# Two linear graph layers with their 72 inner steps written out in place of a loop of 12 bodies

## The edit

In both layers the inner loop over bodies, which was a loop on the engine with a register as its counter, becomes a loop of the program that writes the kernel: 12 bodies of 6 steps are written out one behind the other, with `b` a constant. This holds for SyncE, VectorE, TensorE and ScalarE. The loop over rounds `r` stays a loop on the engine.

```diff
@@ first_layer, steps @@
                         step(r, 0, 0, True, False, False, True, None)
                         step(r, 0, 1, True, True, False, True, None)
-                        with eng.Fori(0, NBODY) as b:
+                        for b in range(NBODY):
                             for k in range(6):
                                 step(r, b * 3 + (1 + k // 2), k % 2, True, True, True, True, (b, k // 3, k % 3))
```

## What the kernel has to compute

```python
h = jnp.maximum(_layernorm(x, axis=-1), 0.0)
# the two linear layers, i = 0 and 1
h_self = h @ W1[i] + b1[i]
h_nb = h @ W0[i] + b0[i]
agg = jax.ops.segment_sum(h_nb[edge_src], edge_dst, num_segments=n)
h = jnp.concatenate([h_self, agg], axis=-1) @ W2[i] + b2[i]
h = h / jnp.std(h, axis=-1, ddof=1, keepdims=True)
...
x = x + h
# then one gated layer over the edges
messages = _gelu(edge_input @ mW1 + mb1) @ mW2 + mb2
gates = jax.nn.sigmoid(_gelu(edge_input @ gW1 + gb1) @ gW2 + gb2)
aggregated = jax.ops.segment_sum(messages * gates, dst, num_segments=x.shape[0])
```

## Baseline

| | before |
|---|---|
| median of 3 runs | 7229.49 us (7229.26 to 7231.48) |
| profiled execution: its time, its span | 7221.46 us, 7219.5 us |
| instructions | 140400 |
| TensorE busy | 6379.0 us (88%) |
| VectorE busy | 3798.9 us (53%) |
| ScalarE busy | 2504.0 us (35%) |
| GpSimd busy | 4908.8 us (68%) |
| instruction queues (q8, q14) | 154 and 210 packets, 2.52 and 1.72 MB |

### One profiled run, no edit

One profiled execution on the slowest core, in us unless ns is written; L12 is line 12 of the kernel. 1 busy time (PEld: TensorE's weight loads), 2 busy tenths in 40 slices (PEclk: granted clock), 3 DMA queues, 4 the chain that ended last, 5 costly groups with the idle time before them and its releaser, 6 DMA issues.

```text
span 7219.5 us, 140400 instructions
## 1 busy us (share of the span) xinstructions
PE 6379.0 (88%) x37124; PEld 5527.4 (77%) x37125; DVE 3798.9 (53%) x14355; ACT 2504.0 (35%) x4837; POOL 4908.8 (68%) x4962
## 2 busy tenths in 40 slices
PE   1099999999988998987999999999999999999998
PEld 1088888888876766666888888888888888888887
DVE  7557787777622222224555555555555555555554
ACT  3056666666511111112233333333233323333333
POOL 1237777777447766656777777777777777777776
PEclk8569999999879999995555555555555555555555
DMA  4256565656578887873333333333333333333332
GB/s 152 87 161 216 212 217 212 216 209 216 181 244 277 284 278 267 272 242 90 94 95 94 94 94 94 94 94 94 94 94 94 94 95 94 94 94 94 94 94 79
DMA packets 497100, 1082.33 MB, mean 150 GB/s; under 512 B 263914, under 2 KB 356211, under 8 KB 457891
## 3 DMA queue, kind: packets, MB, share of 16 engines
q1 hardware_dynamic: 212030, 593.86, 23.3%
q0 software_dynamic: 211632, 454.72, 23.0%
q10 hardware_dynamic: 73074, 29.50, 1.5%
HBM read 778.73 MB, written 302.12 MB: 150 GB/s over the span
## 4 chain that ended last, share of the span: by engine, by line
POOL 41%; issue 13%; POOLq 0%; DMA 0%; PE 0%; DVE 0%; DVEq 0%; ACT 0%; SPq 0%; ACTq 0%
POOL g_got L1908 41%; POOLq L1904 0%; POOLq L180 0%; DMA g_idx<-idx_dram 0%; PE g_seg L2011 0%; DMA g_got<-rows_p,g_idx 0%; DMA g_x_row<-x_mid 0%; DMA out<-g_row 0%; DVEq L1917 0%; ACT L2035 0%; POOLq L1880 0%; DVE g_sums L1920 0%; SPq L429 0%; DVE g_row L2094 0%; PE g_node L1983 0%
## 5 line engine op out<-in xcount | busy, mean ns | idle before, releaser
L1908 POOL DMA_INDIRECT g_got<-rows_p,g_idx x3125 | 2958.0, 947 | 1021.8 <-issue 1021.8
L2001 PE MATMUL g_edge<-w_edge,g_attr 32*128 32x192 f32 (+2 forms) x7500 | 2360.1, 500 | 30.8 <-DMA g_attr<-in_edge_t 30.8
L2001 PEld LDWEIGHTS g_edge<-w_edge,g_attr 32*128 32x128 f32 x7500 | 2044.8, 327 | 98.2 <-issue 74.6
L2011 PEld LDWEIGHTS g_seg<-g_hot,g_msg 128*97 128x97 f32 x6250 | 1067.1, 280 | 571.4 <-DVE g_sums L1920 347.0
L2101 DVE TENSOR_TENSOR g_got<-g_got,g_edge 128x960 f32<-128x960 f32 x625 | 721.5, 1154 | 1440.9 <-DMA g_got<-rows_p,g_idx 1434.7
L2011 PE MATMUL g_seg<-g_hot,g_msg 128*97 128x32 f32 x6250 | 1143.0, 350 | 265.1 <-DVE g_sums L1920 254.6
L2046 ACT ACTIVATE g_got<-g_got 128x480 f32<-128x480 f32 x625 | 376.6, 603 | 2723.0 <-DVE g_got L2101 2723.0
L916 POOL DMA_INDIRECT a_z_got<-g_rows,a_z_src x816 | 969.8, 1189 | 304.7 <-issue 223.2
L882 ACT ACTIVATE blk<-a_build 128x784 bf16<-128x784 f32 x1184 | 966.5, 823 | 469.5 <-PE a_build L877 466.7
L1267 PE MATMUL a_y<-g,blk 128*128 128x288 bf16 x7252 | 1073.9, 287 | 0.2 <-ACT blk L882 0.2
L1715 PE MATMUL b_y<-g,blk 128*128 128x288 bf16 x7252 | 1007.4, 290 | 15.0 <-DMA blk<-blocks_a 15.0
(11 more groups left out here) (273 smaller groups left out, 4671.1 us busy)
## 6 DMA issues: line engine op xcount, KB each, us to landing
blocks_a<-blk SPq DMA_DIRECT2D x148, 1568.0 KB
blk<-blocks_a SPq DMA_DIRECT2D x148, 1568.0 KB
g_got<-rows_p,g_idx POOLq DMA_INDIRECT x3125
g_attr<-in_edge_t SPq DMA_DIRECT2D x625, 80.0 KB
g_rows<-g SPq DMA_DIRECT2D x38, 360.0 KB
a_z_got<-g_rows,a_z_src POOLq DMA_INDIRECT x816
b_z_got<-g_rows,b_z_src POOLq DMA_INDIRECT x816
y_rows<-t_own SPq DMA_DIRECT2D x38, 240.0 KB
```

Of the source, the lines that this page charges most:

```text
L1908: pool.indirect_dma_start(got[:, k, t * pitch:t * pitch + width], None, table, bass.IndirectOffsetOnAxis(idx[:, at:at + 1], axis=0))\
L2001: i = pe.matmul(p_edge[:, RING3[k], a:b], edge[:, k, t * P:(t + 1) * P], w_edge[:, a - first:b - first], start=True, stop=True)
L2011: i = pe.matmul(p_seg[:, 0:WIN], msg[:, k, t, :], hot[:, k, t, :], start=t == 0, stop=t == TPC - 1)
```

## Timing with the edit

The kernel now needs 0.85% less time.

The change took the kernel from 7230.07 us (median of 4 runs, 7229.26 to 7231.48) to 7169.49 us (4 runs, 7165.78 to 7171.10). The ratio is 0.9915, 95% interval 0.9898 to 0.9932: 49 to 74 us less, 60.6 us by the medians. The profiled execution of after took 7170.88 us with a span of 7169.1 us. That of before was with 7221.46 us some 9 us under its median, so the two traces differ by 50.4 us, not by 60.6.

What follows compares the result with a forecast made beforehand. It took TensorE to bound both layers: 35.8 us of gaps, 13 us of slow matmuls and about 15 us of the second layer make 64 us of 7229.5, so 7165 us, range 7135 to 7198.

Steps and rivals of the forecast that it cites:

- Eleven gaps, 35.8 us, are the loop's returns, and they go: First layer: TensorE's 11 waits for VectorE's one-hots, 35.8 us in all, come from the loop's return and vanish.
- VectorE is late with the next pair of one-hots, and TensorE stands 3.43 us at each: Loop returns, first layer: VectorE delivers its next one-hots late, so TensorE stands idle 3.43 us each time.
- An engine that jumps back has nothing queued: Loop returns: an engine jumping back has no work queued, the reason given for the 3.43 us gaps.
- Slow matmuls behind the gaps, 13 us: First layer: TensorE's matmuls run slow after each gap, 1.2 us per return, 11 times, 13 us saved.
- About 15 us of the second layer: Second layer: TensorE's wait for VectorE's one-hots, 14.2 us over 10 times, counted as about 15 us saved.
- The giving back through a wait for gathered rows: Second layer: a closed TensorE gap may return as a wait for GpSimd's gathered rows; no size given.
- The way to the other side, code that comes too late in a straight run: Straight code, 72 steps per engine: late code adds gaps every two steps, some 75 us, 7305 us; slower by over 0.2%: 0.06.
- Register sums do not matter: Semaphore values: fewer register sums are needed, but the engines doing them are ahead; no gain was counted.

Runs made afterwards that it cites:

- the kernel meant to do so: Against before: 12 bodies written out on all engines inside a loop of one pass, its register added to the body's number; 7165.16 us, ratio 0.9918.

## Afterwards

### Why the prediction was right, and where a step of it was wrong

The prediction was 7165 us, 64 us less than before, with a range of 7135 to 7198. Measured: 7169.49 us, 60.6 us less. By its steps:

- **Main cause, as measured.** TensorE's own return in the first layer. Its branch took 3.6 us, eleven times, because the body of 2520 instructions is too long for a cheap jump back: with a body of 1500 instructions, in the second layer, the branch took 0.2 us and the queue that brings in TensorE's code moved 7 packets in the whole layer; when that body was doubled, with half as many returns, the branch took 4.0 us and the queue moved 83. Writing out TensorE alone shortened the first layer by 32.3 of the 49.5 us that the whole change brought there; writing out VectorE as well brought it to 46.6, and VectorE alone gave 1.0. The Trainium skill, Runtime: NRT & Kernel Launch, section Instruction fetch mechanics, states a store of 2048 instructions for TensorE and two blocks of 256 for the others, read ahead in sequence, and a fetch before work goes on when a jump's target is not in it; the traces agree for TensorE, with 0.2 us at 1500 and 3.6 to 4.0 us at 2520 and 2998 instructions.
- **Eleven gaps, 35.8 us, are the loop's returns, and they go.** Right but for the count. The 35.8 us hold ten returns (33.3 us) and one wait of 2.6 us ahead of the loop, which stays; the gap of the eleventh return, 3.0 us, stood in another line. The eleven gaps were 36.3 us, and TensorE's idle time in the first layer fell by 35.7. That the two sums nearly agree is luck.
- **"VectorE is late with the next pair of one-hots, and TensorE stands 3.43 us at each."** This step failed for the first layer. VectorE's one-hots were there 2.1 us before TensorE began (1451.64 against 1453.74 us); TensorE's own branch lasted 3.7 us. With VectorE alone written out the first layer lost 1.0 us of 1473.4 and the eleven gaps stayed, 36.3 us, now named "issue". The wait had been put down to the last semaphore to arrive, while TensorE was still in its own branch. VectorE's return is real, 2.8 us from branch to next register operation, but hidden behind TensorE's; it costs 1.6 us a return only once TensorE's is gone. In the second layer VectorE was indeed late: it stood 7.0 us at a return, and TensorE's wait for its one-hots there, 15.7 us in 11 times, is gone after the change.
- **"An engine that jumps back has nothing queued."** Too general. In the second layer TensorE's return cost 0.3 us and ScalarE's 0.2, with their matmuls and activations going on.
- **Slow matmuls behind the gaps, 13 us.** Right: TensorE's busy time in the first layer fell by 13.8 us for the same work. Behind a gap of 1.6 us, with TensorE alone written out, the matmuls ran at their normal time.
- **About 15 us of the second layer.** Mis-sized: it gave 7.6. TensorE's idle time fell by 13.1 us, but its busy time grew by 5.5 us. With VectorE alone written out the layer was 14.9 us shorter, so some 7 us may have come back with TensorE's steps written out, whose returns there had cost nothing to begin with; one trace for each kernel does not show it. The giving back through a wait for gathered rows was small: that wait was 95.4 us before and 97.3 after.
- **The way to the other side, code that comes too late in a straight run.** It did not come as a gap: in the first layer TensorE has, after the change, no wait but 5.9 us for ScalarE. What the second layer gave back may be its small relative, which no run settles.
- **Register sums do not matter.** Right as far as known. In the first layer TensorE's idle time before the change was 41.9 us, 36.3 of it the returns and 5.6 waits for ScalarE, and with ScalarE and SyncE left in their loops that layer was within 3 us of the whole change. No run kept the register work of all engines and took only the returns away: the kernel meant to do so, 7165.16 us, had only 33 instructions more than the change, whose trace has 2470 fewer than before.

So the sum came out near because it was built on the gaps themselves and the slow matmuls behind them, 49 us, which go whoever holds them. That the engine named was the wrong one in the first layer did not hurt it, because the change took the returns of both away; that was luck. The second layer's error of 7 us was small beside it.

With the first layer alone written out, and the second layer's loop as before, the kernel took 0.9916 of before, no more than the whole change (0.9915). The second layer was 17.9 us shorter there with its loop unchanged, and VectorE's loop, which now began elsewhere in the program, returned in 0.3 us in place of 7.0 us; writing the layer out brought nothing beyond that.

### What to carry to other kernels

A loop's return costs each engine by its own body, and here for VectorE by where the body lay: read the duration of the branch and the time to the loop's next register operation for each engine, and write out (or shorten) only the bodies whose return is dear and lies on the path. A gap once per body that the profile puts down to another engine may be the waiting engine's own return; look whether the engine named had finished long before. Longer bodies with fewer returns are no half-way measure: a body that grows too long turns cheap returns into dear ones, here 0.2 into 4 us.

### What the runs showed that I had not expected

- VectorE's return of the same body of 304 instructions cost 7.0 us or 0.3 us, depending on what lay before it in the program; the second layer was 17.9 us shorter with no change of its own. The queue of code that was at work while VectorE stood moved 77 packets in that layer in the one case and 21 in the other. The same section of the Trainium skill gives blocks of 256 instructions, of which two are held: a body of 304 then touches two or three of them by where it begins. Counted from the start of VectorE's program, though, it touches two in both cases (it begins 33 and 93 instructions into a block). The reading needs the program to lie shifted against the blocks, which the traces do not show; it is argued. VectorE's body in the first layer, 443 instructions and also less than two blocks, cost 2.8 us a return.
- A dear return has different prices: TensorE 3.5 to 4.3 us, ScalarE 2.9 us in the first and 5.2 us in the second layer (both with bodies doubled), VectorE 2.8 and 7.0 us. All three pay more in the second layer, whose DMA share is 0.81 against 0.60; why is open.
- With TensorE's steps written out the second layer took 6 to 10 us longer than with its loop, in every comparison, each of one trace. Its queue of code moved 73 packets there in place of 7 or 8; whether they are the cause is open.
